# Order of GpSimd's indirect transfers in the preparation of a graph network kernel

### Which function is being tuned?

```python
e_feat = jnp.concatenate([x[rol], x[col], edge_attr], axis=-1)
h = jax.nn.relu(e_feat @ W1 + b1)
v = h @ W2 + b2
x_cand = jax.ops.segment_max(v, col, num_segments=num_nodes)
x = _layernorm(x + jnp.maximum(x_cand, x[:, -v.shape[-1]:]))
...
h = _gat(x, ...); h = elu(...); h = _gat(h, ...); h = elu(...); out = _gat(h, ...)
x = _layernorm(x + out)
```

### Which lines change?

Only the order of GpSimd's instructions in the preparation changes. The fine search comes behind the first 42 gathers of block 0, and the last ten columns of block 0 come behind the fine search. The scatters of x and the gather of `x0` come next, and block 1's gathers (`fetch(1, ...)`) behind them.

```diff
+    LATE0 = 10
...
             copy_index(0, 0, CB)
             copy_index(1, CB, CB)
-            fetch(0, 0, PG0, 0, None, None, 0)
+            pool.wait_ge(s_index, 1)
+            pool.sem_inc(s_begun, 1)
+            for j in range(PG0 - LATE0):
+                gather_one(slot0[0][:, j, 0:D], x, index[:, 0, j:j + 1], s_xs[0])
             pool.wait_ge(s_rows, 1)
             pool.wait_ge(s_dstd, 32)
             for c in range(NV):
                 gather_one(fine[:, c, :], dst_d.rearrange("p (i w) -> (p i) w", w=W), fine_i[:, c:c + 1], s_fine)
-            fetch(1, CB, PG0, 1, 16 * PG0, None, CB)
+            for j in range(PG0 - LATE0, PG0):
+                gather_one(slot0[0][:, j, 0:D], x, index[:, 0, j:j + 1], s_xs[0])
             pool.wait_ge(s_x, 48)
             pool.wait_ge(s_idx, 1)
             pool.wait_ge(s_zero, 32)
             for c in range(NCOL):
                 scatter_one(xd_d, start_i[:, c:c + 1], xn[:, c, :], s_xscat)
             gather_one(x0[:, :], x, dst0_i[:, :], s_x0)
+            fetch(1, CB, PG0, 1, 16 * PG0, None, CB)
             with pool.Fori(1, ROUNDS - 1) as r:
```

### Where does the old version spend its time?

One profiled execution on the slowest core, in us unless ns is written; L12 is line 12 of the kernel. 1 busy time (PEld: TensorE's weight loads), 2 busy tenths in 40 slices (PEclk: granted clock), 3 DMA queues, 4 the chain that ended last, 5 costly groups with the idle time before them and its releaser, 6 DMA issues. The chain is left out here.

```text
span 13662.5 us, 180514 instructions
## 1 busy us (share of the span) xinstructions
PE 11654.3 (85%) x56329; PEld 9834.4 (72%) x56329; DVE 7350.0 (54%) x16439; ACT 8573.3 (63%) x15277; POOL 10151.9 (74%) x10563
## 2 busy tenths in 40 slices
PE   2699999999948999999946999999983899999993
PEld 1577777777737888888835888888872788888883
DVE  2344454444435666666644666666652566666664
ACT  0466666666636777777734777777762677777772
POOL 6577777777777777777777777777777777777776
PEclk9899999999968999999977999999996999999996
DMA  6122222222211211222211222112211122222121
GB/s 223 49 66 65 65 65 69 65 65 65 59 29 44 49 46 45 49 49 49 48 37 27 49 48 49 46 45 49 49 45 25 43 49 49 48 49 48 44 49 36
DMA packets 586441, 733.65 MB, mean 54 GB/s; under 512 B 279291, under 2 KB 499419, under 8 KB 553309
## 3 DMA queue, kind: packets, MB, share of 16 engines
q1 hardware_dynamic: 210059, 492.06, 11.8%
q0 software_dynamic: 335584, 184.08, 9.4%
q10 hardware_dynamic: 40688, 56.23, 1.2%
HBM read 428.25 MB, written 303.29 MB: 54 GB/s over the span
## 5 line engine op out<-in xcount | busy, mean ns | idle before, releaser
L989 PE MATMUL psum<-parts,onehot_t 128*128 128x476 f32 x37800 | 8381.3, 384 | 660.8 <-ACT onehot_t L1150 503.6
L989 PEld LDWEIGHTS psum<-parts,onehot_t 128*128 128x128 f32 x37800 | 7224.9, 192 | 1816.7 <-ACT onehot_t L1150 562.9
L756 POOL DMA_INDIRECT ringg<-table_d,index x6969 | 6716.6, 964 | 2123.8 <-issue 2111.0
L1144 ACT ACTIVATE apart<-keyb,iota_key 128x256 bf16<-128x256 f16 x9450 | 3902.0, 494 | 0.0
L1150 ACT ACTIVATE onehot_t<-apart,onesn 128x1792 fp32r<-128x1792 bf16 x1350 | 2422.5, 1794 | 1378.6 <-PE psum L989 1367.1
L756 POOL DMA_INDIRECT ring<-in_x,index x2623 | 2517.9, 960 | 979.4 <-issue 832.5
L1633 DVE TENSOR_TENSOR xt_sb<-psum,h_sb 128x952 f32<-128x952 f32 x1350 | 1537.2, 1139 | 1719.1 <-PE psum L989 1696.9
L882 PE MATMUL psum<-parts,onehot_t 128*128 128x448 f32 x8400 | 1915.4, 381 | 53.4 <-DVE parts L1406 53.4
L882 PEld LDWEIGHTS psum<-parts,onehot_t 128*128 128x128 f32 x8400 | 1605.3, 197 | 161.3 <-issue 53.8
L1637 DVE TENSOR_REDUCE ringg<-xt_sb 128x68 f32<-128x952 f32 x1350 | 1546.0, 1145 | 46.4
L1696 DVE TENSOR_TENSOR_SCAN ringg<-ex,sumc,ringg 128x64 f32<-128x64 f32 (+1 forms) x5202 | 1381.4, 334 | 5.4
(11 more groups left out here) (222 smaller groups left out, 4438.3 us busy)
## 6 DMA issues: line engine op xcount, KB each, us to landing
scan_d<-ringg SPq DMA_DIRECT2D x150, 1152.0 KB, 4.7
ringg<-table_d,index POOLq DMA_INDIRECT x6969
keyb<-keys_d SPq DMA_DIRECT2D x150, 576.0 KB, 5.7
xd_d<-ringg ACTq DMA_DIRECT2D x1, 51568.0 KB, 157.3
ringg<-xd_d SPq DMA_DIRECT2D x50, 1024.0 KB, 4.6
scan_d<-nd_all SPq DMA_DIRECT2D x50, 1024.0 KB, 4.3
ring<-in_edge_attr SPq DMA_DIRECT2D x49, 1024.0 KB, 11.3
ring<-in_x,index POOLq DMA_INDIRECT x2623
```

The source lines that it names most:

```text
L756: pool.indirect_dma_start(out=rows, out_offset=None, in_=table, in_offset=bass.IndirectOffsetOnAxis(ap=index, axis=0)).then_inc(signal, 16)
L989: last = pe.matmul(sel_ps[i % RS][:, t, :], onehot_t[:, (k0 + i) % RT, c, t * P:(t + 1) * P], parts[:, part, c * C1 * FG:(c + 1) * C1 * FG ...
L1144: last = act.activation(apart[:, i % RE, c, :], keys, ACT.Square, bias=iota_key[:, c:c + 1])
```

### How fast was the old version?

| what | value |
|---|---|
| time, median of 3 runs | 13661.65 us (13658.35 to 13662.0) |
| the profiled execution | 13664.41 us, span 13662.5 us |
| TensorE busy | 11654.3 us, 85% |
| GpSimd busy (POOL) | 10151.9 us, 74%, 10563 instructions |
| VectorE busy (DVE) | 7350.0 us, 54% |
| ScalarE busy (ACT) | 8573.3 us, 63% |

### Faster or slower?

About level: a run takes 0.45% less time than it did.

The kernel with the new order takes 13602.19 us (median of 6 runs, 13598.82 to 13607.51), beside 13661.83 us for the kernel before (6 runs, 13658.35 to 13663.55): 59.6 us less. The ratio is 0.9955, with a 95% interval of 0.9944 to 0.9967: a small gain, but a clear one, as the slowest run after (13607.51) lies 50.8 us under the fastest before. The forecast was 13598 us, in a range of 13584 to 13622. The profiled execution after took 13598.82 us, span 13596.8 us.

The account below looks back on a forecast made before the run. The prediction took GpSimd's issue of indirect transfers, 1.25 us each, to bound the kernel where the change acts. Scatters beginning at 243 in place of 307.55 move all later work 64 us: 13661.65 - 64 = 13598 us, range 13584 to 13622.

Parts of the forecast that it names:

- The chain: Ahead of block 0: fine search, start_i, scatters of x, then block 0; scatters start 64 us earlier and later work follows.
- The price of the moved work: Block 1's gathers behind the scatters: rows there by about 441, before block 0's transposes at about 461; idling 85.5 to some 20 us.
- the rival account: In the sixteen-gather runs: GpSimd's total of work sets the end, so 20 us slower in either place, 13622; no chance given.
- the start of the scatters: On GpSimd after the fine search: landing about 227, plus VectorE's 15.6 us, so scatters begin at 243 in place of 307.55.
- the sum: Whole kernel: scatters and all later work 64 us earlier, 13661.65 - 64 = 13598 us.
- stalls and landing together: Fine search: 99 gathers x 1.25 us end near 223; some microseconds of stalls bring the landing to about 227.
- The strongest counter-case: Scatters overlap stores and edge loads; if ten took 6.00 us, 50 us would go back, for 13648 us; no separate chance given.

### Why was the prediction right, and where a step missed?

The main cause of the 59.6 us (13661.83 to 13602.19 us) is that block 1's 52 gathers no longer stand on GpSimd between the fine search and the scatters of x. With this part of the change alone the kernel took 45.1 us less than before on the same chip, ratio 0.9962 [0.9948, 0.9976], and its trace shows block 2's gathers beginning 50.3 us earlier, of 59.4 us with the whole change.

**The chain was read rightly.** The prediction said that block 0 waits for the scatters of x, that these wait for indices from the fine search, and that all later work moves with them. The first scatter moved from 307.55 to 247.16 us and block 2's first gather from 525.05 to 465.66 us; 60.4 and 59.4 us of shift stand beside 59.6 us in the time. From the gather of `x0`, right behind the scatters, to block 2's first gather it is 86.4 to 87.9 us in all eight traces, wherever the scatters stand. Sixteen extra gathers (20 us of issue) ahead of the scatters cost 21.8 us more than the same sixteen behind block 1's gathers.

**The price of the moved work was read rightly.** The prediction put block 1's gathers (65 us) into GpSimd's idle wait for block 0's transposes and expected 85.5 us of idling to shrink to some 20. It shrank to 20.43 us. That idle time was free room: sixteen more gathers in it brought it to 1.32 us and left the kernel 59.5 us under the kernel before. GpSimd's total of work, the rival account, doesn't set the end here.

**The two parts are not a sum of two gains.** Putting the fine search (99 gathers that find where each node's edges start, and so the indices of the scatters) ahead of block 0's last ten gathers made the indices ready 6.8 us earlier, 246.26 in place of 253.05. Alone it changed the time by +3.2 us, ratio 1.0003 [0.9993, 1.0012], as the 52 gathers still stood between. Only with them gone does it count, for then GpSimd waits for the indices: without it 18.01 us idle, with it 1.22 us. By the traces, block 2's gathers start at 474.78 us without it and 465.66 with it, 9.1 us. By the medians of one chip it is 14.4 us: 13630.01 us with only block 1's gathers moved, and 13615.62 us with both parts and the sixteen extra gathers in the idle time.

**The step that missed: the start of the scatters, by 4 us.** The prediction had the fine windows landed at 227 and the scatters at 243; they were at 230.65 and 247.16, so the sum gave 64 us in place of 59.6. The search began at 101.10 and not 99.2. Most of that is the start of everything: the first gather of all came at 41.49 after and 40.21 before, and over the eight traces it lies between 39.69 and 41.49. For stalls and landing together the prediction allowed 4 us; they took 5.8 us, as the search's first gather took 5.44 us in place of 0.94. That stall wasn't chance: it is there in all six traces with the new place of the search (5.44 or 5.45 us). There the search starts just as VectorE begins a comparison of 3.51 us with both inputs in SBUF, the memory that the core's engines work from; that this holds the gather fits what is said below and wasn't varied by itself. The last 0.9 us lie between the indices (246.26) and the first scatter (247.16), a term that the prediction put at nothing.

**The strongest counter-case named the wrong cause.** The prediction took a scatter of 6.00 us as the price of issuing beside stores and loads, and feared ten such for 50 us. In the kernel after, the scatters met this traffic (from 247 to 300 us the mean busy share of the DMA engines was 0.59), and after a few of 0.99 to 1.48 us at their start they kept 0.97 us. The two long ones (2.42 and 5.28 us) fell between 300 and 312 us, where that share was 0.28. The whole of the scatters took 131.6 us (247.16 to 378.77), beside 131.0 us before (307.55 to 438.57). The longest lies under VectorE's subtraction of 128x3136 floats, with both inputs in SBUF. Doing this subtraction five times in place of once gave five scatters of 6.00, 5.26, 5.23, 5.23 and 5.21 us, and a time 20 us above that of a control that put sums of 128x3136 floats (20.7 us in all) in the same place; beside the sums each scatter took its 0.97 us. So it is the kind of instruction that counts, and not that VectorE is busy. That it isn't how much is written either rests on one row of the kernel after, a `tensor_scalar` of 5.47 us with one input and an output as large as the subtraction's, which held no scatter back.

The Trainium skill, in SBUF — State Buffer, "Who interferes with whom", says that a VectorE instruction with two SBUF inputs contends with a GpSimd instruction that reads SBUF, and that `tensor_reduce` never contends on trn2. Both agree with these runs: 5.2 us a scatter beside the subtractions, 0.97 us beside the sums. The same section tells of a probe in which `tensor_tensor` did not stall DMA, with an inferred reason, that writing the descriptors needs only the write side. For these indirect scatters the measurement differs: each was held for about as long as a subtraction of 5.5 us, and took 5.2 us in place of 0.97.

### What carries over to other kernels?

Where one engine issues transfers in program order, find the first wait of the next stage and follow it back through that queue: work that the stage needs only later can cost up to its whole length when it stands ahead, and nothing while it fits into the idle time behind. Look for that idle time before moving anything; here 85 us of it lay behind the scatters, and 65 us of gathers went in. Ask too what the engine will wait for once that work is gone: with these gathers moved alone, 18 us of the 65 came back as a wait for the indices. A reorder that makes data ready sooner pays only once the consumer's own queue no longer lies between.

### What did the runs show of the hardware?

- GpSimd's issue of an indirect transfer is held back by VectorE's `tensor_tensor` with both inputs in SBUF: a scatter took 5.2 us beside a subtraction of 5.5 us, one getting through per instruction, and of block 0's last ten gathers three took 1.92, 2.76 and 2.75 us beside comparisons of 2.12 us. It is not held back by `tensor_reduce`: sixteen scatters in a row at 0.96 to 0.97 us beside 20.7 us of sums. Nor was it by a `tensor_scalar` on 128x3136 int32 elements (5.47 us, one input): 0.96 to 0.97 us a scatter.
- VectorE's cast from float to float of 128x3136 elements (1.79 us) also lay beside a long scatter, 2.42 us in the kernel after, and 2.23 us in the run with more sums, where a sum and no subtraction comes next. No run varied that instruction by itself.
- The first gather of the fine search took 5.44 us in the kernel after. VectorE ran a 3.51 us comparison with both inputs in SBUF and a 1.84 us `tensor_scalar` in that time; the gather ended 0.1 us after the second. In the kernel before, the gather that met these two instructions was one of block 0's, and it took 4.42 us (100.45 to 104.87). This fits the same cause and wasn't varied either.
